# Expert choice, slots and class tokens moved along the feed-forward quads of a vision tower

## The edit

The last quad's router products, the choice of the expert and the sums behind the slots leave the mixing stage and go into quads 0 and 1 of the feed-forward stage, on TensorE, ScalarE and VectorE alike. Slots (`fill`, `picks`) and class tokens come one quad later. `fc1_of` takes a function that it calls at its third tile (the first that writes bank 4); the waits for class banks 4 and 5 stand there and no longer ahead of `fc1_of`. The sums use banks 4 and 5 in place of 2 and 3, and their order is awaited in `fc1_of(1)`. `chT` is placed first in its group of stage memory, and the mark `pre` stands ahead of `nmax` in the list of steps. The calls behind the last image are put in the same order. The diff is cut: those last three parts are left out, and unchanged lines for the most part.

```diff
...
                 load_piece(0)
-                kept_and_stored(b, 0, 2)
+                kept_and_stored(b, 0, 3)
                 sp.wait_ge(pE.sem, pE.value(b + 1, "out0"))
                 load_piece(1)
-                kept_and_stored(b, 2, NQ)
+                kept_and_stored(b, 3, NQ)
...
                 for p in range(2):
-                    router_turn(b, NQ - 1, p, 4 + p, xg)
+                    router_turn(b, NQ - 1, p, 6 + p, xg)
...
             def last_logits(b):
...
+            def route_sums(b):
+                pe.wait_ge(dR.sem, dR.value(b, "onehot"))
+                flat = onehot[:, :, :].rearrange("p e c -> p (e c)")
+                mm(bank(4, T, E * NC), tri, flat, start=True, stop=True)
+                pR.mark(mm(bank(5, T, E * NC), ones[0:T, 0:T], flat, start=True, stop=True), "sums")
...
             def front(b, after=None):
...
-                def route_sums():
-                    pe.wait_ge(dR.sem, dR.value(after, "onehot"))
-                    flat = onehot[:, :, :].rearrange("p e c -> p (e c)")
-                    mm(bank(2, T, E * NC), tri, flat, start=True, stop=True)
-                    pR.mark(mm(bank(3, T, E * NC), ones[0:T, 0:T], flat, start=True, stop=True), "sums")
...
                 for i in range(NQ):
                     stage_c(i, i < NQ - 1)
-                    if after is not None and i == 1:
-                        last_turned(after)
-                    if after is not None and i == 2:
-                        last_logits(after)
-                    if after is not None and i == 4:
-                        route_sums()
...
                 def class_turned():
...
-                    pe.wait_ge(S["gelu_done"], FT * NQ * b + 4)
+                    pe.wait_ge(S["gelu_done"], FT * (NQ * b + 1) + 4)
...
                 def class_flags():
...
-                    pe.wait_ge(S["gelu_done"], FT * (NQ * b + 1) + 3)
+                    pe.wait_ge(S["gelu_done"], FT * (NQ * b + 2) + 3)
...
                 def class_out(half):
...
-                    pe.wait_ge(S["gelu_done"], FT * (NQ * b + 2 + 2 * half) + 4)
+                    pe.wait_ge(S["gelu_done"], FT * (NQ * b + 3 + 2 * half) + 4)
...
-                def fc1_of(i):
+                def fc1_of(i, freed=lambda: None):
...
                     for f in range(FT):
+                        if f == 2:
+                            freed()
                         if f >= 4:
...
                         for k in range(2):
...
-                def fed_quad(i):
+                def ordered():
+                    if after is not None:
+                        pe.wait_ge(dR.sem, dR.value(after, "prio"))
+                        hold(pe)
+                def hidden_read():
+                    pe.wait_ge(dE.sem, dE.value(b, "pre"))
+                    hold(pe)
+                def flags_read():
+                    pe.wait_ge(dE.sem, dE.value(b, "flags"))
+                    hold(pe)
+                def first_half_read():
+                    pe.wait_ge(dE.sem, dE.value(b, "out3"))
+                    hold(pe)
+                def second_half_read():
+                    pe.wait_ge(dE.sem, dE.value(b, "res"))
+                    hold(pe)
+                    if after is not None:
+                        pe.wait_ge(S["h2_ready"], 2 * (b * NQ + NQ - 1) + 1)
+                        fill(after, NQ - 2)
+                def filled(i):
                     if after is not None:
                         fill(after, i)
-                    fc2_of(i)
...
                 turn_next(-1)
                 if after is not None:
-                    pe.wait_ge(dR.sem, dR.value(after, "prio"))
+                    pe.wait_ge(S["h1_ready"], 2 * NQ * b + 2 * NQ + 2)
...
+                    last_turned(after)
                 fc1_of(0)
+                if after is not None:
+                    pe.wait_ge(S["gelu_done"], FT * NQ * b + 3)
+                    hold(pe)
+                    last_logits(after)
+                turn_next(0)
+                fc2_of(0)
+                if after is not None:
+                    route_sums(after)
+                fc1_of(1, ordered)
+                turn_next(1)
                 class_turned()
-                turn_next(0)
                 class_hidden()
-                fed_quad(0)
+                filled(0)
+                fc2_of(1)
                 class_back()
-                pe.wait_ge(dE.sem, dE.value(b, "pre"))
-                fc1_of(1)
-                turn_next(1)
+                fc1_of(2, hidden_read)
+                turn_next(2)
...
-                fed_quad(1)
-                pe.wait_ge(dE.sem, dE.value(b, "flags"))
-                fc1_of(2)
-                turn_next(2)
+                filled(1)
+                fc2_of(2)
+                fc1_of(3, flags_read)
+                turn_next(3)
...
-                fed_quad(2)
-                pe.wait_ge(dE.sem, dE.value(b, "out3"))
-                fc1_of(3)
-                turn_next(3)
-                fed_quad(3)
-                fc1_of(4)
+                filled(2)
+                fc2_of(3)
+                fc1_of(4, first_half_read)
                 turn_next(4)
-                class_out(1)
-                fed_quad(4)
-                pe.wait_ge(dE.sem, dE.value(b, "res"))
+                filled(3)
+                fc2_of(4)
                 fc1_of(5)
                 turn_next(5)
-                fed_quad(5)
-                fc1_of(NQ - 1)
-                fed_quad(NQ - 1)
+                class_out(1)
+                filled(4)
+                fc2_of(5)
+                fc1_of(NQ - 1, second_half_read)
+                filled(NQ - 1)
+                fc2_of(NQ - 1)
...
             def last_turned(b):
...
-                    router_turned(b, NQ - 1, p, 4 + p, xR)
+                    router_turned(b, NQ - 1, p, 6 + p, xR)
...
-            def last_kept(b):
-                router_kept(b, NQ - 1, 4)
+            def last_root(b):
...
                     mixed(i)
                     if after is not None and i == 0:
                         router_deviation(after, NQ - 1)
-                    if after is not None and i == 1:
-                        last_turned(after)
-                    if after is not None and i == 2:
-                        last_kept(after)
                     if after is not None and i == 3:
-                        route_exp(after)
+                        last_root(after)
                 xt_out(b * (TPASS * NQ) + NQ - 1)
...
                 xt_out(b * (TPASS * NQ) + NQ)
+                if after is not None:
+                    last_turned(after)
                 act.wait_ge(dC.sem, dC.value(b * NQ + NQ - 1, "keep"))
...
                 gelus(0)
+                if after is not None:
+                    router_kept(after, NQ - 1, 4)
+                turned_next(0)
+                if after is not None:
+                    route_exp(after)
+                gelus(1)
                 act.wait_ge(pE.sem, pE.value(b, "turned"))
...
-                turned_next(0)
+                turned_next(1)
+                if after is not None:
+                    act.wait_ge(dR.sem, dR.value(after, "posx"))
+                    hold(act)
                 act.wait_ge(pE.sem, pE.value(b, "hidden"))
...
                 aE.mark(A(cext[:, 1:2], cext[:, 1:2], ACT.Exp), "exp")
-                gelus(1)
-                turned_next(1)
+                gelus(2)
+                turned_next(2)
                 act.wait_ge(dE.sem, dE.value(b, "pre"))
...
                           cpre[:, :, :].rearrange("p a n -> p (a n)"), ACT.Gelu), "gelu")
-                with act.Fori(2, NQ - 1) as i:
+                with act.Fori(3, NQ - 1) as i:
...
             def last_routed(b):
-                router_scale(b, NQ - 1)
                 for p in range(2):
                     router_pair(b, NQ - 1, p, xg)
...
             def last_square(b):
+                settle(dQ, b * NQ + NQ - 1, "rstd")
+                hold(dve)
                 dI.mark(cp(h[:, :, MEAN], mv[3][:, :, 0]), "mean")
...
             def route_order(b):
...
-                dR.mark(nc.vector.tensor_tensor_scan(flat[0], w("reset")[:, 0:E * NC], bank(3, T, E * NC), 0.0,
+                dR.mark(nc.vector.tensor_tensor_scan(flat[0], w("reset")[:, 0:E * NC], bank(5, T, E * NC), 0.0,
...
-                dR.mark(tt(flat[0], flat[0], bank(3, T, E * NC), ALU.subtract), "excl")
+                dR.mark(tt(flat[0], flat[0], bank(5, T, E * NC), ALU.subtract), "excl")
...
-                dR.mark(tt(flat[0], flat[0], bank(2, T, E * NC), ALU.add), "prio")
+                dR.mark(tt(flat[0], flat[0], bank(4, T, E * NC), ALU.add), "prio")
...
                 for i in range(NQ):
                     mixed(i, first_normal if i == NQ - 1 else lambda: None)
-                    if after is not None and i == 0:
-                        last_routed(after)
                     if after is not None and i == 1:
```

(81 more changed lines are left out.)

## What the kernel has to compute

```python
# feed-forward block, after a layer norm: class tokens and patches
patch_out = gelu(patch_tokens @ fc1_w.T + fc1_b) @ fc2_w.T + fc2_b
gate_logits = einsum('bnd,nrd->bnr', l2norm(cls_tokens), l2norm(gate_pair)) + balance_bias
route_probs = softmax(gate_logits)
chosen_route = argmax(route_probs)
hid_all = gelu(einsum('bnd,ahd->bnah', cls_tokens, atom_in_w) + atom_in_b)
route_candidates = einsum('bnrh,nrdh->bnrd', hid_all[:, n, src], atom_out_w[dst]) + atom_out_b[dst]
cls_out = chosen candidate * chosen probability
# expert block: which expert takes a token, and in which slot
normed = x * rsqrt(mean(x**2) + EPS) * ln_w
probs = softmax(normed @ w_router)
expert_idx = argmax(probs)
priority = cumsum(one_hot(expert_idx), axis=1)
keep = one_hot(expert_idx) * (priority <= CAP)
pos = priority - 1
```

## The kernel as it stood

| | |
|---|---|
| median of three runs | 5245.38 us (5240.36 to 5250.44) |
| profiled execution, its own time | 5246.76 us |
| its span | 5244.9 us |
| TensorE products, busy | 4643.9 us (89%) |
| VectorE, busy | 2905.8 us (55%) |
| ScalarE, busy | 1916.7 us (37%) |
| GpSimd, busy | 1550.7 us (30%) |
| mean granted clock of TensorE | 0.929 |

### Profiler output for the unedited kernel

The page is one execution under the profiler, slowest core; times in us unless marked ns, Lnnn a source line. Parts: engine busy times, 40 slices in busy tenths (PEclk is TensorE's granted clock), DMA queues, the critical chain, the costliest instruction groups (busy, mean ns, idle before and its releaser), DMA issues.

```text
span 5244.9 us, 144210 instructions
## 1 busy us (share of the span) xinstructions
PE 4643.9 (89%) x54006; PEld 3815.7 (73%) x54006; DVE 2905.8 (55%) x8045; ACT 1916.7 (37%) x4338; POOL 1550.7 (30%) x2206
## 2 busy tenths in 40 slices
PE   6989989898989989899888989899898989888698
PEld 6678867787667867777677877777687876676466
DVE  4346655566546664566545664466545665566432
ACT  2334443344333443344433443244433443344211
POOL 0123322233123321333223321233122332243244
PEclk9999989999999989999999989899898989898799
DMA  4001001100101001000110001000011001000233
GB/s 146 21 12 31 14 23 48 28 23 6 53 27 29 18 21 50 19 28 10 47 32 24 22 15 44 27 27 14 23 47 29 27 1 52 27 2 1 74 105 88
DMA packets 124744, 174.43 MB, mean 33 GB/s; under 512 B 6565, under 2 KB 116258, under 8 KB 122018
## 3 DMA queue, kind: packets, MB, share of 16 engines
q1 hardware_dynamic: 117794, 155.18, 9.8%
q0 software_dynamic: 6528, 13.51, 0.9%
HBM read 123.45 MB, written 45.23 MB: 32 GB/s over the span
## 4 chain that ended last, share of the span: by engine, by line
PE 59%; issue 21%; DVE 8%; POOL 7%; ACT 2%; DMA 1%; POOLq 0%; DVEq 0%; ACTq 0%; SPq 0%
PE PS L683 10%; PE PS L701 7%; PE PS L460 7%; PE PS L484 5%; PE PS L1042 3%; PE PS L923 3%; PE PS L873 2%; PE PS L452 2%; PE PS L1052 2%; PE PS L905 2%; POOL U L2294 2%; POOL qk L2255 2%; PE PS L808 2%; POOL U L2298 2%; PE PS L758 1%
## 5 line engine op out<-in xcount | busy, mean ns | idle before, releaser
L683 PE MATMUL PS<-xT,W 96*128 96x448 f32 x1344 | 555.0, 572 | 36.6 <-DVE U L1841 31.6
L2016 DVE TENSOR_TENSOR U<-PS,cq 112x384 f32<-112x384 f32 x448 | 184.0, 452 | 562.3 <-PE PS L923 562.2
L683 PEld LDWEIGHTS PS<-xT,W 96*128 96x128 f32 x1344 | 269.1, 202 | 292.0 <-issue 282.4
L484 PE MATMUL PS<-W,xs 128*112 128x192 f32 x2240 | 436.3, 347 | 45.0 <-issue 19.0
L1209 ACT ACTIVATE U<-PS,W 128x448 f32<-128x448 f32 x336 | 213.1, 634 | 655.0 <-PE PS L683 654.9
L701 PE MATMUL PS<-W,U 128*112 128x192 f32 x2688 | 450.2, 328 | 0.7 <-ACT U L1209 0.7
L701 PEld LDWEIGHTS PS<-W,U 128*112 128x112 f32 x2688 | 434.0, 177 | 3.5 <-ACT U L1209 1.8
L2005 DVE TENSOR_TENSOR U<-PS,W 112x336 f32<-112x336 f32 x896 | 392.5, 499 | 78.3 <-PE PS L873 69.3
L484 PEld LDWEIGHTS PS<-W,xs 128*112 128x112 f32 x2240 | 382.1, 188 | 66.8 <-issue 28.1
L460 PE MATMUL PS<-W,xT 96*112 96x216 f32 (+1 forms) x1792 | 373.6, 354 | 22.5 <-ACT xT L1344 21.4
L1083 ACT ACTIVATE xT<-PS 96x448 f32<-96x448 f32 x448 | 230.0, 536 | 405.0 <-PE PS L452 402.7
(11 more groups left out here) (300 smaller groups left out, 9213.8 us busy)
## 6 DMA issues: line engine op xcount, KB each, us to landing
xs<-xin SPq DMA_DIRECT2D x112, 560.0 KB, 4.2
U<-packed SPq DMA_DIRECT2D x16, 1440.0 KB, 6.5
rows<-h SPq DMA_DIRECT2D x56, 343.0 KB
out<-U SPq DMA_DIRECT2D x56, 336.0 KB, 2.9
W<-wi SPq DMA_DIRECT2D x16, 576.0 KB, 4.9
hc<-wo_e SPq DMA_DIRECT2D x16, 576.0 KB, 5.8
W<-packed SPq DMA_DIRECT2D x1, 5472.0 KB, 15.8
W<-packed SPq DMA_DIRECT2D x1, 3840.0 KB, 13.7
```

What stands on the lines that cost most here:

```text
L484: m = mm(o, xs[:, p, plane, (2 * j + row) * OUTW:(2 * j + row + 2) * OUTW], conv_w[:, tap, :], start=tap == 0, stop=tap == TAPS - 1, skip_ ...
L683: m = mm(PS[:, 2 + f % 4, 0:4 * T], halves["fc1"][:, k, f * 128:(f + 1) * 128], xT[:, k, :, :].rearrange("p c t -> p (c t)"), start=k == 0 ...
```

## Expected

The prediction took TensorE to bound the kernel. Gains of 13 us less 11 gave 2 us in each of seven images, and 5 in the first: 19 us, so 5226 us, range 5185 to 5268.

## Measured

The edit saved 0.86% of the run time.

The change made the kernel faster: 5199.39 us median of four runs (5183.14 to 5217.67) against 5247.91 of four runs of the kernel before, a ratio of 0.9914 (95% interval 0.9885 to 0.9942), so 45 us with 15 to either side.

What follows compares the result with a forecast made beforehand.

Steps and rivals of the forecast that it cites:

- the mixing stage with its router steps moved out: Mixing stage, each of seven images: about 9.5 us freed, 3.5 us of router work moves to feed-forward, 6 remain.
- the class waits moved to the third tile of fc1: fc1 of quad 1: hides 3 us of the 4.17 us wait and spares most of the slow start, about 5.5 us.
- a new wait for the order of places: Third tile of fc1 of quad 1: TensorE stands 8 us, then restarts slowly, 3 more; 11 us lost per image.
- the sum of the moves: Seven images: 7.5 us gained in mixing and first fc1 against 11 lost at the new wait, costing about 24 us.
- the first fc1: First fc1 of the feed-forward stage: perhaps 1.5 us gained from the clock.
- The way in which the time was to end slower: Mixing stays paced by ScalarE's copies, frees 3 us less; store 3 us later; each image loses 4; 5270 us; slower 0.21.

## Afterwards

### Why the direction was right, and the size about half

The forecast was 5226 us, faster by 19, from three terms: the mixing stage with its router steps moved out, the class waits moved to the third tile of fc1, and a new wait for the order of places. The kernel took 5199.39 us, 45 us less by the ratio 0.9914.

**The main cause is the wait at the third tile.** In the kernel before, fc1 of quad 1 waited 4.2 us for the class banks and then ran slowly, 16.1 us with the wait; its first two tiles write other banks and did not need it. With only this part of the change made in the kernel before, that fc1 took 10.6 us and the whole kernel 0.9902 of the time (0.9853 to 0.9951). With only this part undone in the changed kernel (three of its four waits put back), the gain vanished: 0.9998 (0.9974 to 1.0022). The forecast gave it 5.5 us in each of seven images and 5 in the first, 43 us together. By itself in the kernel before, it brought 5.5 in each of the seven and 4.3 in the first, and the two runs put it at 51 us with 26 to either side and 44 us with 19 to either side. In the changed kernel its traced share is smaller, 3.1 us in each of the seven and 1.9 in the first, as the class tokens that come one quad later had already shortened the wait from 4.2 us to 2.4. For the seven images this term was right. In the first image it failed: the changed kernel's feed-forward stage took 138.8 us there and 138.6 before, as fc1 of quad 2 then waited 2.06 us for ScalarE's gelu, which stood behind a class step.

**The step that failed is the sum of the moves.** The forecast let the moves cost about 24 us: 7.5 gained in the mixing stage and the first fc1 against 11 lost at the new wait, in seven images. With the class waits at the head again, so nearly with the moves alone, the kernel took 0.9998 of the time before, no difference within 13 us. Both sides of that sum were under-sized, the gain by more. That these errors have opposite signs is luck, and it helped the time to fall inside the stated range.

- The mixing stage fell from 45.0 to 30.2 us, 14.8 us; the forecast had 9.5. It was read from one image, whose stage of 42.1 us was the shortest of the seven, and even there the forecast's own figures (seven quads of 4.2 us, from 1284.75) end at 1314 us and not at 1316. And it counted idle time more than clock: of the 14.8 us, 4.0 are idle time, 4.7 are router products that moved elsewhere (1.2, 1.7 and 1.8 us; forecast 3.5), and the other 6 are the same products, faster. The granted clock over the stage rose from 0.81 to 0.94 in the mean of seven, and from 0.90 to 0.98 in the image that was read. The first fc1 gained 2.2 us (forecast 1.5), and the class tokens that come one quad later about 3, which the forecast did not have.
- The forecast looked at the waits for one engine, and most of the idle time that went was a wait for another. It had TensorE wait for VectorE's additions behind the choice of the expert. That wait did go (3.7 us in the image that was read, 2.0 to 2.1 in four others, 0.4 in two), but shorter waits for additions took its place: 3.4 us in a stage before, 3.3 after. The waits for ScalarE's copies, which stood behind the router's copies, fell from 3.2 us to 0.3, and a wait of 1.0 us for the router's tokens left the stage. Both kinds had slow products behind them: the eight behind the choice took 2.90 us in place of 1.55 in five of the seven images, the eight behind the second wait for ScalarE (1.12 us) took 2.66 to 2.90 in six. VectorE's time is enough to stretch the stage as far: with eleven spare VectorE operations put there and nothing else, the stage took 44.8 us, eight products behind the longest wait took 2.90 us in place of 1.55, and the kernel 1.0129 of the time before. No run put the router's products and copies back alone, so how the 6 us of slower products divide between the engines is not shown.
- The new wait came where it was forecast and was longer: 10.7 us and not 8, then 3.0 us of slow restart, as forecast. In the third image the addition behind the row store came 8.6 us after the weight piece was issued (forecast 8). Counted from the end of fc1 of quad 0, the order came at 25.2 us (forecast 23.5), and TensorE wanted its third tile at 14.6 (forecast 15.5).
- Part of the lateness, about 1.6 us, is VectorE work beside GpSimd: one step of the choice of expert, with two inputs in SBUF, took 2.23 us, where one of the same shape took 0.62, and it ended 0.5 us after the GpSimd operation that had begun before it. The Trainium skill, SBUF — State Buffer, section "SBUF: two separate sides", has the two engines share a port pair that the one that starts first holds for its whole instruction. The trace agrees: from the end of the GpSimd operation the step took 0.5 us more, close to its usual 0.62.

**The new wait came from VectorE's order.** VectorE runs its program in order, and the three steps that TensorE needs stood behind additions that wait for a store. With these steps put ahead of the additions, the wait of 10.7 us and its slow restart disappeared, although the store still held VectorE for 3.25 us, and the kernel took 0.9804 of the time before (0.9759 to 0.9849). TensorE then waited 2.4 to 2.9 us per image for tokens that are prepared behind the same additions, so the store did not become free.

The way in which the time was to end slower, a mixing stage that stays paced by ScalarE's copies, did not happen: with the router's products and their copies gone from it the stage took 30 us, its waits for ScalarE came to 0.3 us, and the longest wait in it was one for VectorE, 1.4 us.

What stays open: the stages account for 32 of the 45 us. That covers what the two profiled executions differ by, 29 us, for the profiled execution of the changed kernel was the slowest of its four (5183 to 5218 us, median 5199). Of the executions nearer the median there is no trace, so the other 13 us, which lie inside the 15 us of uncertainty, were not traced to a line.

### What to carry to other kernels

A wait for a buffer belongs ahead of the first instruction that writes it, not ahead of the group; with this alone changed, 4.2 us of wait and a slow restart became about 1 us of wait. When work moves to another stage, ask of each in-order engine what now stands ahead of the step that the bottleneck needs, above all a wait for a store. Read such a stage over all its repetitions, with the waits summed by what ended them, and count what the slower clock behind a gap costs beside the gap.

### What the runs showed of the hardware

The slower clock outlasts a gap, and it is a good part of its price. A wait of 10.7 us at the third tile of fc1 was followed by 3.0 us lost in the next sixteen products, in the mean of seven images; in the third image the granted clock over the first 5.7 us behind it was 0.50, the lower of the two levels (1.2 GHz). In the run with spare VectorE work, 9.1 us of further idle time in a stage came with 5.5 us of slower products.

The length of one gap does not fix that price. In the changed kernel, waits of 1.2 to 1.4 us in the mixing stage cost nothing more: the eight products behind them took 1.56 us in all seven images. In the kernel before, the eight products behind a wait of 1.12 us took 2.66 to 2.90 us in six of seven images (granted clock 0.51 over 2.6 us of it in the second image) and 1.55 us in the third (granted clock 1.00). In those six images the eight products just ahead of that wait had taken 2.43 to 2.75 us, in the third 1.47.
